# Involution from a column-first copy of x, with tap sums shared between DMA and GpSimd

**Trace summary.** One profiled execution on the slowest core, in us unless ns is written; L12 is line 12 of the kernel. 1 busy time (PEld: TensorE's weight loads), 2 busy tenths in 40 slices (PEclk: granted clock), 3 DMA queues, 4 the chain that ended last, 5 costly groups with the idle time before them and its releaser, 6 DMA issues.

```text
span 773.7 us, 15110 instructions; the slowest of 8 cores (768.8 to 773.7 us)
## 1 busy us (share of the span) xinstructions
PE 692.3 (89%) x5630; PEld 583.4 (75%) x5630; DVE 646.4 (84%) x863; ACT 546.7 (71%) x1129; POOL 504.4 (65%) x336
## 2 busy tenths in 40 slices
PE   1006899999999999999997999999998999999997
PEld 0003699899999999999985888888886777777775
DVE  5767699999999999999996999999995455555555
ACT  0000577777777777777763888888886999999994
POOL 0500499999999999999994666666661444544443
PEclk9999999999999999999999999999999999999999
DMA  8991000000000000000003989998998465565562
GB/s 249 316 316 68 1 2 1 1 2 1 1 2 1 1 2 1 1 2 1 2 1 89 194 188 206 207 202 198 201 187 172 150 210 194 196 215 191 193 217 110
DMA packets 109680, 86.97 MB, mean 112 GB/s; under 512 B 70692, under 2 KB 87976, under 8 KB 109608
## 3 DMA queue, kind: packets, MB, share of 16 engines
q1 hardware_dynamic: 109608, 86.01, 41.8%
HBM read 35.39 MB, written 33.82 MB: 89 GB/s over the span
## 4 chain that ended last, share of the span: by engine, by line
PE 63%; POOL 13%; DVE 10%; DMA 5%; SPq 5%; issue 2%; ACT 2%; POOLq 0%; DVEq 0%; ACTq 0%
PE ps L1260 18%; PE ps L1384 10%; PE ps L1228 8%; POOL arena L468 8%; PE ps L1433 7%; DVE arena L1009 5%; PE ps L1254 5%; POOL arena L464 4%; PE ps L1173 4%; DMA X<-x_in 4%; SPq L364 4%; PE ps L1213 4%; PE ps L1445 3%; DVE arena L931 2%; PE ps L1247 1%
## 5 line engine op out<-in xcount | busy, mean ns | idle before, releaser
L931 DVE TENSOR_TENSOR arena<-ps,arena 128x1536 f32<-128x1536 f32 (+1 forms) x192 | 291.6, 1568 | 6.4 <-PE ps L1254 6.0
L443 POOL TENSOR_TENSOR place<-arena 128x1536 f32<-128x1536 f32 x32 | 110.9, 3465 | 57.4 <-DVE arena L931 57.2
L478 POOL TENSOR_TENSOR arena<-arena 128x512 f32<-128x512 f32 x64 | 81.2, 1269 | 101.3 <-ACT arena L712 101.3
L1260 PE MATMUL ps<-consts,arena 128*128 128x128 f32 x912 | 115.8, 275 | 1.5 <-DVE arena L931 1.0
L1260 PEld LDWEIGHTS ps<-consts,arena 128*128 128x128 f32 x912 | 100.8, 140 | 14.6 <-ACT X L585 10.4
L443 POOL TENSOR_TENSOR arena<-arena 128x1536 f32<-128x1536 f32 x31 | 107.8, 3477 | 5.5 <-DVE arena L931 5.4
L1364 PE MATMUL ps<-arena 128*128 128x258 f16 x768 | 95.6, 273 | 4.2 <-DMA arena<-arena 1.9
L1353 PE MATMUL ps<-wk_parts,arena 128*128 128x256 f16 x768 | 95.6, 275 | 3.5 <-POOL arena L468 3.5
L1384 PE MATMUL ps<-arena,place 128*128 128x512 f16 x384 | 88.4, 379 | 0.0
L1353 PEld LDWEIGHTS ps<-wk_parts,arena 128*128 128x128 f16 x768 | 75.6, 99 | 14.3 <-POOL arena L468 4.3
L1364 PEld LDWEIGHTS ps<-arena 128*128 128x128 f16 x768 | 73.7, 96 | 16.3 <-issue 2.9
(11 more groups left out here) (160 smaller groups left out, 1365.5 us busy)
## 6 DMA issues: line engine op xcount, KB each, us to landing
x_store<-arena SPq DMA_DIRECT2D x64, 256.0 KB, 2.8
arena<-x_store SPq DMA_DIRECT2D x64, 256.0 KB, 3.1
out_dram<-X SPq DMA_DIRECT2D x31, 512.0 KB, 3.1
X<-x_in SPq DMA_DIRECT2D x13, 1024.0 KB, 26.4
X<-x_in SPq DMA_DIRECT2D x6, 512.0 KB, 17.2
arena<-arena SPq DMA_TRANSPOSE x64, 3.3
consts<-consts_in SPq DMA_DIRECT2D x1, 616.0 KB
out_dram<-X SPq DMA_DIRECT2D x2, 256.0 KB, 2.1
```

Of the source, the lines that this page charges most:

```text
L443: nc.gpsimd.tensor_tensor(total, prod[:, rows, 0:KW, :], prod[:, rows, 2 * KW:TAPS, :], ALU.add).then_inc(sum_two, 1)
L478: nc.gpsimd.tensor_tensor(q_sb[:, par, h, :], q_sb[:, par, h, :], q_act[:, par, h, :], ALU.add).then_inc(q_ready, 1)
L931: return nc.vector.tensor_tensor(prod[:, r:r + 2, tap:tap + taps, :].rearrange("p r k (g c) -> p r k g c", c=GC), tap_weights(pair)[:, h, ...
L1260: return mm(ps[:, INV_BANK + r // 2, o:o + P], source, turns[:, KERNEL_COLS[k % KW], :], start=start, stop=stop, is_transpose=True)
```

**Starting point.**

| | us |
|---|---|
| median of the runs | 774.43 |
| profiled execution, its own time | 775.53 |
| span of its slowest core (core 0) | 773.7 |
| TensorE matmul busy | 692.3 (89%) |
| VectorE busy | 646.4 (84%) |
| ScalarE busy | 546.7 (71%) |
| GpSimd busy | 504.4 (65%) |

**Reference program.**

```python
def L0(x, w1, b1, wd, bd, w2, b2):        # involution, x is the group-normalised input
    y = einsum('oc,bchw->bohw', w1, x) + b1                    # 256 -> 64 channels
    y = depthwise_conv3x3(y, wd, padding=1) + bd
    w = (einsum('oc,bchw->bohw', w2, y) + b2).reshape(B, 16, 3, 3, H, W)
    xp = pad(x.reshape(B, 16, 16, H, W), 1)
    out = 0
    for kh in range(3):
        for kw in range(3):
            out = out + xp[:, :, :, kh:kh+H, kw:kw+W] * w[:, :, kh, kw][:, :, None]
    return out.reshape(B, 256, H, W)

def L1(x, Wq, bq, Wk, bk, Wv, bv):        # linear attention, 8 heads of 32 channels
    q, k, v = softplus(Wq x + bq), softplus(Wk x + bk), Wv x + bv
    kv = einsum('bpmn,bpcn->bpmc', k, v)
    norm = 1 / einsum('bpnc,bpc->bpn', q, sum_n(k) + 1e-6)
    return einsum('bpnm,bpmc,bpn->bpcn', q, kv, norm)

# x: (8, 256, 128, 128) float32; gn: group norm, 32 groups of 8 channels
x = x + L0(gn(x), ...)
x = x + L1(gn(x), ...)
```

**Modification.** Every row pair and block of the involution is treated in another way, with the same nine products.

- The host passes a second copy of x with the column first. `ring_mean` fills a block of the ring, now twelve rows, with minus the group means, and a DMA issued by GpSimd adds the copy's rows to it (`accum_op=ALU.add`). The turning on TensorE (`fill`) and its copies (`xt_out`) go, as does `normalise`; `y` is made from X itself with weights scaled by 1/std and a shifted bias, and `add_mean` multiplies by 1/std.
- VectorE makes two side taps, then three taps of the row below, then three of the row above. The middle tap moves to GpSimd, which reads weights that ScalarE copies out of PSUM.
- GpSimd adds two or one of the middle row's taps to those of the row below; a second DMA adds the three taps of the row above to them. What isn't added goes to TensorE directly. The sums have three buffers and the PSUM sums three banks.

```diff
-RING = 8
+RING_BLOCKS = 3
+RING = RING_BLOCKS * BR
 ROWT = CH
-ARENA = RING * ROWT + BR * TAPS * CH
-FILLS = BR * HALVES // 4
+TAP_SET = 2 * KW * CH
+SUM_SLOTS, TERM_SLOTS, MIDDLE_SLOTS = 3, 2, 2
+ARENA = RING * ROWT + (SUM_SLOTS + TERM_SLOTS + MIDDLE_SLOTS - 1) * TAP_SET
 PAIRS = ROWS // 2
+ADDED_TAPS = (2, 1)
+DMA_PAIRS = PAIRS - 2
 GN_EPS = 1e-5
...
         arena = sb("arena", [P, ARENA])
-        xt = arena[:, 0:RING * ROWT]
-        ring = xt.rearrange("p (r c) -> p r c", r=RING)
-        prod = arena[:, RING * ROWT:].rearrange("p (s k c) -> p s k c", s=BR, k=TAPS)
-        sums = [place[:, :].rearrange("p (s k c) -> p s k c", s=2, k=KW), prod[:, 2:BR, 2 * KW:TAPS, :]]
+        ring = arena[:, 0:RING * ROWT].rearrange("p (r c) -> p r c", r=RING)
+        tap_sets = [place[:, :]] + [arena[:, at:at + TAP_SET] for at in range(RING * ROWT, ARENA, TAP_SET)]
+        tap_sets = [words.rearrange("p (r k c) -> p r k c", r=2, k=KW) for words in tap_sets]
+        sums, terms, middles = [tap_sets[n] for n in (4, 1, 2)], [tap_sets[n] for n in (3, 0)], [tap_sets[n] for n in (5, 6)]
+        mean_diagonal = arena[:, ARENA - TAP_SET:ARENA - TAP_SET + HALVES * P].rearrange("p (h n) -> p h n", h=HALVES)
+        all_ones = arena[:, ARENA - P:ARENA]
...
-        def add_products(s, pair):
-            rows, total = slice(2 * pair, 2 * pair + 2), sums[pair]
...
+        def centre_taps(s, pair):
+            p = 2 * s + pair
+            pool.wait_ge(centre_out, p + 1)
+            if p >= MIDDLE_SLOTS:
+                pool.wait_ge(direct_done, p - MIDDLE_SLOTS + 1)
+            if pair == 0:
+                pool.wait_ge(ring_ready[s % RING_BLOCKS], 16 * (s // RING_BLOCKS + 1))
+            row = 2 * p % RING
+            nc.gpsimd.tensor_tensor(halves_first(middles[p % MIDDLE_SLOTS][:, :, KW - 1, :]),
+                                    centres[:, pair, :, :, :].unsqueeze(4).to_broadcast([P, 2, 2, GROUPS, GC // 2]),
+                                    halves_first(ring[:, row:row + 2, :]), ALU.mult).then_inc(centre_done, 1)
+        def ring_rows_in(b):
+            pool.wait_ge(ring_set, b + 1)
+            slot = b % RING_BLOCKS
+            nc.gpsimd.dma_start(ring[:, slot * BR:(slot + 1) * BR, :].rearrange("p r c -> p (r c)"), x_turned[:, b, :],
+                                accum_op=ALU.add).then_inc(ring_ready[slot], 16)
+        def add_taps(p):
+            pool.wait_ge(below_done, p + 1)
+            total, taps = sums[p % SUM_SLOTS], ADDED_TAPS[p % 2]
+            nc.gpsimd.tensor_tensor(total[:, :, 0:taps, :], total[:, :, 0:taps, :], middles[p % MIDDLE_SLOTS][:, :, 0:taps, :],
+                                    ALU.add).then_inc(taps_added, 1)
+        def add_rows(p):
+            pool.wait_ge(mult_done, p + 1)
+            pool.wait_ge(taps_added, p + 1)
+            nc.gpsimd.dma_start(sums[p % SUM_SLOTS].rearrange("p r k c -> p (r k c)"), terms[p % TERM_SLOTS].rearrange("p r k c -> p (r k c)"),
+                                accum_op=ALU.add).then_inc(rows_added[p % TERM_SLOTS], 16)
+        ring_rows_in(0)
+        ring_rows_in(1)
+        for s in range(NB):
+            for pair in range(2):
+                p = 2 * s + pair
+                centre_taps(s, pair)
+                if pair == 1 and ahead(s, 2):
+                    ring_rows_in(s + 2)
+                if p < DMA_PAIRS:
+                    add_taps(p)
+                    add_rows(p)
+                elif p == DMA_PAIRS:
+                    pool.wait_ge(mult_done, p + 1)
+                    total = sums[p % SUM_SLOTS]
+                    nc.gpsimd.tensor_tensor(total, total, terms[p % TERM_SLOTS], ALU.add).then_inc(end_added, 1)
     def attention():
...
-    def normalise(b, par):
+    def ring_mean(b):
+        act.wait_ge(mean_mm, 1)
         if b >= 2:
-            act.wait_ge(xt_mm, FILLS * (b - 1))
-        for h in range(HALVES):
-            ins = nc.scalar.activation(
-                xn[:, par, h, :, :].rearrange("p r c -> p (r c)"), X[:, h, bass.ds(b * BP, BP)],
-                ACT.Identity, bias=gn_shift[:, h:h + 1], scale=gn_rstd[:, h:h + 1])
-        ins.then_inc(xn_ready, 1)
+            act.wait_ge(mult_done, 2 * b - 3)
+            act.wait_ge(centre_done, 2 * (b - RING_BLOCKS) + 2 if b >= RING_BLOCKS else 1)
+        slot = b % RING_BLOCKS
+        nc.scalar.copy(ring[:, slot * BR:(slot + 1) * BR, :], ps[:, MEAN_BANK, 0:CH].unsqueeze(1).to_broadcast([P, BR, CH])).then_inc(ring_set, 1)
+    def centre_weights(p):
+        act.wait_ge(w_ready, p + 1)
+        if p >= 2:
+            act.wait_ge(centre_done, p - 1)
+        nc.scalar.copy(centres[:, p % 2, :, :, :], middle_weights(p % 2)).then_inc(centre_out, 1)
...
-    def xt_out(b, par, f):
-        if 2 * b - 2 + f > 0:
...
+    def add_mean(q):
         act.wait_ge(inv_ready, 2 * q + 2)
         for h in range(HALVES):
-            ins = nc.scalar.activation(X[:, h, bass.ds(q * 2 * COLS, 2 * COLS)], ps[:, INV_BANK + pair, h * 2 * COLS:(h + 1) * 2 * COLS],
-                                       ACT.Identity, bias=gn_mean[:, h:h + 1], accum_out=x1_lines[:, h, bass.ds(q, 1)])
+            ins = nc.scalar.activation(X[:, h, bass.ds(q * 2 * COLS, 2 * COLS)], ps[:, INV_BANKS[q % 3], h * 2 * COLS:(h + 1) * 2 * COLS],
+                                       ACT.Identity, bias=gn_mean[:, h:h + 1], scale=gn_rstd[:, h:h + 1], accum_out=x1_lines[:, h, bass.ds(q, 1)])
         ins.then_inc(x1_done, 1)
...
+        ring_mean(0)
+        y_high_out(0)
+        y_low_out(0)
+        ring_mean(1)
+        y2_out(0, 0)
+        y_high_out(1)
+        y_low_out(1)
+        centre_weights(0)
+        for s in range(NB):
+            centre_weights(2 * s + 1)
+            if s >= 2:
+                add_mean(2 * s - 3)
             if ahead(s, 1):
-                y_high_out(s + 1)
-                y_low_out(s + 1)
...
+                y2_out(s + 1, (s + 1) % 2)
+            if s >= 2:
+                sum_x1(s - 2)
+            if ahead(s, 2):
+                ring_mean(s + 2)
+            elif s == NB - 2:
+                clear_edge()
             if ahead(s, 1):
-                xt_out(s + 1, 1 - par, 0)
-            if s > 0:
...
+                centre_weights(2 * s + 2)
+            if s >= 1:
+                add_mean(2 * s - 2)
+            if ahead(s, 2):
+                y_high_out(s + 2)
+                y_low_out(s + 2)
+        add_mean(PAIRS - 3)
+        sum_x1(NB - 2)
+        add_mean(PAIRS - 2)
...
-                                          gn_rstd[:, h:h + 1], gn_shift[:, h:h + 1], ALU.mult, ALU.add)
-        ins.then_inc(xn_ready, 1)
+            ins = nc.vector.tensor_scalar(w1_s[:, h, :], w1_s[:, h, :], gn_rstd[:, h:h + 1], None, ALU.mult)
+        ins.then_inc(w1_ready, 1)
         nc.vector.reciprocal(gn_std[:, :], gn_rstd[:, :]).then_inc(std_in, 1)
+        dve.wait_ge(b1_mm, 1)
+        nc.vector.tensor_tensor(b1_all[:, :], ps[:, Y2_BANK, 2 * COLS:2 * COLS + 1], b1_s, ALU.add).then_inc(b1_ready, 1)
...
-        def products(s, par, pair):
-            row, r = BR * s + 2 * pair, 2 * pair
...
+        def products(s, pair):
+            p = 2 * s + pair
+            dve.wait_ge(centre_out, p + 1)
+            here = 2 * p % RING
+            middle, below, above = middles[p % MIDDLE_SLOTS], sums[p % SUM_SLOTS], terms[p % TERM_SLOTS]
+            def multiply(products_to, taps, h, start):
                 return nc.vector.tensor_tensor(
-                    prod[:, r:r + 2, tap:tap + taps, :].rearrange("p r k (g c) -> p r k g c", c=GC),
+                    products_to[:, :, 0:taps, :].rearrange("p r k (g c) -> p r k g c", c=GC),
                     tap_weights(pair)[:, h, :, 0:taps * GROUPS].rearrange("p r (k g) -> p r k g", g=GROUPS).unsqueeze(4).to_broadcast([P, 2, taps, GROUPS, GC]),
-                    ring_rows(start).unsqueeze(2).to_broadcast([P, 2, taps, CH]).rearrange("p r k (g c) -> p r k g c", c=GC),
+                    row_pair(ring, start % RING, (start + 1) % RING).unsqueeze(2).to_broadcast([P, 2, taps, CH]).rearrange("p r k (g c) -> p r k g c", c=GC),
                     ALU.mult)
-            if s == 0 and pair == 0:
-                dve.wait_ge(xt_evac, 1)
...
+            if p == 0:
+                dve.wait_ge(ring_ready[0], 16)
+            if p >= MIDDLE_SLOTS:
+                dve.wait_ge(taps_added, p - MIDDLE_SLOTS + 1 if p < PAIRS - 1 else DMA_PAIRS)
+                dve.wait_ge(direct_done, p - MIDDLE_SLOTS + 1)
+            multiply(middle, KW - 1, 2, here).then_inc(sides_done, 1)
+            if p >= SUM_SLOTS:
+                dve.wait_ge(inv_ready, 2 * (p - SUM_SLOTS) + 2)
+            if pair == 1:
+                if ahead(s, 1):
+                    dve.wait_ge(ring_ready[(s + 1) % RING_BLOCKS], 16 * ((s + 1) // RING_BLOCKS + 1))
+                else:
+                    dve.wait_ge(edge_clear, 1)
+            multiply(below, KW, 1, here + 1).then_inc(below_done, 1)
+            if p >= TERM_SLOTS:
```

(187 more changed lines are left out.)

144 lines of the change are left out of this document (46 added, 98 removed).

**Estimate beforehand.** VectorE and TensorE were taken as full, GpSimd as setting the new pace: 10.13 to about 9.3 us a block, 0.8 us on 32 blocks, 26 us, nearly nothing at the ends, giving 749 us, range 734 to 815.

**Effect.** Slower: a run takes 4.8% more time than it did.

The changed kernel took 811.42 us (median of four runs, 809.7 to 814.47) against 774.33 us before (773.38 to 774.95): a ratio of 1.0484, with a 95% interval of 1.0449 to 1.052. It is 37 us slower. (In some executions of any kernel here the cores of one die are slower as a whole: ratios leave such executions out, and the medians of three of the experiments take in one each.) The profiled execution took 814.47 us, and the span of its slowest core, core 2, is 812.7 us; the eight spans lie between 795.0 and 812.7 us, those of before between 768.8 and 773.7 us.

A forecast was written before the change was run, and what follows sets the result against it.

The forecast's parts named there:

- What bounded the kernel before: Involution: VectorE and TensorE both full, 40.00 us busy of 40; VectorE repeats a pair of rows every 5.06 us.
- What VectorE would do without the middle product: Involution on VectorE: taking the middle product off saves 0.60 us a pair, leaving 4.46 us a pair, 8.9 us a block.
- What GpSimd would need, 9.1 us a block: Involution on GpSimd: 6.2 us of products and additions plus three DMA issues of 0.9 to 1.0 us, slightly above VectorE's pace.
- The term that failed: Added DMA of x and two sums in the involution: 2.1 MB a block at 316 GB/s, 6.6 us, hidden behind compute.
- The strongest way to slower: Involution DMA: accumulation reads source and destination, 4.2 MB and 13.3 us a block, 875 us; full doubling unlikely, any slowdown 0.35.
- Two term buffers leave a sum about 7 us to land: Involution, two buffers for products of the row above: each sum's DMA has about 7 us to land.
- Nearly nothing at the ends: Ends of the involution: almost no time change, as the first ring rows come by DMA instead of a pass and turn.

**Why the prediction was wrong.**

The prediction was 749 us, 3% faster, from a pace of 9.3 us a block; the kernel took 811.4 us, 5% slower than before, at 10.7 to 11.2 us a block.

**What bounded the kernel before: right.** VectorE and TensorE were both busy 40.00 of 40 us, a block in 10.13 us.

**What VectorE would do without the middle product: right.** The prediction gave 4.46 us a pair, 8.9 us a block. With the sum DMAs copying instead of adding, VectorE made blocks in 8.93 us where it did not wait. TensorE, forecast at 8.8 us a block, made one in 8.92 us where it led the chain (with half of each sum added).

**750.7 us with copied sums, close to the 749 us forecast: in part luck.** The pace of that run was 9.03 to 9.11 us a block, better than the 9.3 us of the prediction, and its ends were worse. Slowest core against slowest core, the stretch from the first product to the last 24 turns shrank by 30.2 us (321.9 to 291.7 us), where 26 us had been forecast, and the ends, put at nearly nothing, took 5.2 us more.

**What GpSimd would need, 9.1 us a block: near, with one term left out.** Where its chain can be followed without other waits, with half of each sum added, a block takes 9.56 us. Its parts: issues of 0.87, 0.85 and 0.84 us, against 0.9 to 1.0 us; two centre products of 1.11 us, against 1.28 us; additions of 2.35 and 1.32 us, against 2.4 and 1.28 us. What the prediction put at nothing is the pause before a sum's issue, which waits for GpSimd's own addition: some 0.55 us, twice a block. With copied sums, where two of the issues take 0.58 us, the chain is 9.05 us. So even with the DMA engines out of the way the adding kernel would have gone at about the 9.5 us a block and the 763.5 us of the run with half sums, and not at 749 us; no run shows this for full sums.

**The term that failed: 2.1 MB of adding DMA a block at the 316 GB/s of the load, "6.6 us, hidden, provided accumulation costs little more than a copy".** It took 10.7 to 11.2 us a block, at 189 to 197 GB/s with the DMA engines full (share 0.99 to 1.03). This is the main cause of the outcome: with half the bytes of each sum added, and as many issues, the kernel fell from 811.4 to 763.5 us, below the 773.7 us of the kernel before; with the adding taken out of the sums alone, bytes, packets and waits unchanged, to 750.7 us; with the adding taken out of x's rows alone, to 783.0 us. Of the 61 us that copied sums give, 48 us come with half the bytes, and the traces put most of the other 13 us down to GpSimd, whose issue of a sum takes 0.58 us when it copies and 0.87 us when it adds.

What adding costs can be worked out from the queue's share of the span. A block's share is 10.8 us of all 16 engines (42.5% of 812.7 us over 32 blocks), 6.95 us with copied sums (29.7% of 748.8 us) and 7.2 us with half of each sum added (30.3% of 759.9 us). If the share goes by bytes, the sums cost 2 x (10.8 - 7.2) = 7.2 us added and 7.2 - (10.8 - 6.95) = 3.35 us copied: adding costs 2.1 times what copying costs. The estimate leaves packet overheads out, so it may be off by some tenths. Another way to it uses the first two DMAs of x, which run with nothing else in the DMA engines: in 66 to 86 us they take, over the eight cores, 29 to 34% of 20 us when they add and 16 to 19% when they copy, some 3.2 and 1.75 us each, a factor of 1.8 from HBM. With 3.2 us taken off for x, the sums cost 7.6 us added and 3.75 us copied, a factor of 2.0.

The Trainium skill, page "Collectives: The Full Stack", section "The bandwidth ceiling: the fold count and why AG ≠ RS ≠ AR", says of ReduceScatter, whose transfers add, that "it's slower because the add needs two source reads", at about half the rate of AllGather, whose transfers copy. The factor of 2.0 to 2.1 between added and copied sums agrees with it.

**The strongest way to slower was the right mechanism with a wrong size.** The prediction named the case that adding reads source and destination and put 13.3 us a block and 875 us on it, twice the time of the load's 316 GB/s. The factor was about right and the base too slow for the sums: by the estimates above, on-chip sums copied take 3.35 to 3.75 us for 1.57 MB, not the 5.0 us that 316 GB/s would give. (The x rows, from HBM, took 1.75 us copied, near the 1.7 us of that rate.) The prediction named the reason why the load was a poor base, that it comes from HBM, and took it as a reason to doubt the doubling, when it only spoke for a faster base.

**"Two term buffers leave a sum about 7 us to land": a real limit, missed by 2 us.** This is the number of buffers for the products of the row above. Sums landed after 8.8 and 9.2 us. A third buffer for the products of the row above, with the DMAs full size and adding, took the kernel to 803.5 us (1.0324 of before, from 1.0484): about 1.6% of the time was in that loop. More buffers can't be expected to bring the rest, since all cores then stood at 197 to 200 GB/s with a DMA share of 1.03 to 1.04.

**"Nearly nothing at the ends": wrong by some 7 us on core 0.** The first large product of VectorE came 1.2 us later. At the other end, GpSimd has the 1536-element sum of the last pair but one (3.43 us) and the last centre product (1.04 us) ahead of the last turns, the 24 last turns took 5.00 us in place of 3.03 us, and from there to the attention's first product 13.9 us in place of 10.1 us. On core 0 the mean granted clock of TensorE was 0.66 of full speed in 430 to 440 us, where the last turns began, after TensorE had been busy 7.11 of 10 us, and 0.66 again in 450 to 460 us; before it was 1.00 over the last turns (400 to 410 us) and 0.94 and 0.89 in the two steps of 10 us behind them. No run took the ends by themselves, so this part rests on the traces alone.

**A further few us lie between the cores.** The mean of the eight spans rose from 771.1 to 802.7 us, 31.6 us, and the slowest from 773.7 to 812.7 us, 39 us. In 120 to 400 us the two cores with the longest spans, 809.3 and 812.7 us, moved 188 and 189 GB/s at a DMA share of 0.99, the two with the shortest, 795.0 and 796.6 us, 197 and 196 GB/s at 1.03. GB/s over share is the same for all (190 to 191), so the DMA engines of the slow cores were not slower but stood free more often. Which wait leaves them free on those cores and not on others stays open; a third buffer evened it out.

**What to carry to other kernels.**

An adding DMA isn't a free adder: count its bytes about twice (here 1.8 to 2.1 times), against the rate of a copy between the same memories, and set that beside the pace that the compute engines leave; here 2.1 MB a block filled the DMA engines for longer than a block had taken. When work moves to an idle engine, ask first whether the amount fits at that engine's own price, and only then for waits and buffers. A run in which the new transfers copy instead of add shows, with all waits in place, what the rest of a change is worth, but it makes the issue on GpSimd cheaper too; a run with half the bytes and the same issues parts the two.

**What the runs showed of the hardware that had not been expected.**

- Sums of 768 KB from on-chip to on-chip memory landed after 8.8 to 9.2 us when added and after 3.6 to 4.8 us when copied. The queue was also fuller when adding: by the landing times some 2.5 transfers were in flight (27.7 us in a block of 11.3 us), and 1.6 when the sums copied (14.1 us in 9.05 us).
- The mean packet (5 KB) of the GpSimd queue took 408 ns with everything added and 263 ns with the sums copied (share of the span x 16 engines / 13536 packets).
- An issue on GpSimd costs more when the DMA adds, whatever the other DMAs do: in the chains 0.85 to 0.89 us for a sum and 0.83 to 0.87 us for x when they add, 0.56 to 0.58 us for a sum and 0.51 to 0.52 us for x when they copy. The timeline shows 1.19 us for the adding issue of x and 1.89 us for the 512-element addition behind it (1.28 us before the change), but these records overlap: from the end of the operation before the issue, at 226.20 us, to the end of the addition, at 228.34 us, are 2.14 us, 0.84 us of issue and 1.31 us of addition.
- Per busy time of the DMA engines the rate of this mix of adding DMAs was the same on all cores, 190 to 191 GB/s; the cores differed in how full they kept the engines, 0.99 to 1.03, and with one more buffer all stood at 1.03 to 1.04.
